# Rotating the residual with a centred matrix in the fourth norm of a two-layer transformer kernel

### What does this kernel compute?

```python
x = x + attn0(layernorm(x))          # 16 heads, causal
x = x + ffn0(layernorm(x))           # fp8 weights, 768 wide
x = x + attn1(layernorm(x))          # one head
x = x + ffn1(layernorm(x))
def ffn1(x):                         # 1024 wide
    x = fwht(x * SU_ug) / SCALE
    x_up = x @ W_up.T * (Wscale_ug[:INTER] * SCALE)
    x_gate = x @ W_gate.T * (Wscale_ug[INTER:] * SCALE)
    x = silu(x_gate) * x_up
    x = fwht(x * SU_dp) / SCALE
    return x @ W_down.T * (Wscale_dp * SCALE)
```

### What was edited?

The weights `ug` are no longer rotated; the eight `rotate_ug` and their copies by ScalarE are gone. Instead, ScalarE makes four signed copies of `had`, TensorE sums their columns, and VectorE subtracts the mean (`had_centred`); the resulting 256x256 matrix both centres and rotates. In the fourth norm TensorE transposes `x3` itself while VectorE still computes mean and variance, multiplies it with that matrix, and the factor of the norm is applied to the result, half by VectorE and half by ScalarE. Two more transposes and copies give `xs`.

The products `wvp` and `bvp` move from the third norm to the second, and `rotate_wd` from the fourth norm to the third, before GpSimd's scaling by the row, which now works on the rotated weights. Of the nine `fp8_top`, four go to the first attention's end (head pair 6), two to the first FFN, three to the second FFN. The first softmax of the second attention is scaled by ScalarE instead of VectorE. GpSimd's second and third `wd_lo` wait for the fourth norm. The selection of a core's own tokens by `own_ident` on TensorE stays.

```diff
 # TensorE
-            rotate_ug(0)
...
-            for n in range(1, 5):
-                rotate_ug(n)
-            pe.wait_ge(ug_done, 1)
+            pe.wait_ge(loaded_l1w, 16)
+            for n in range(KC):
+                mm = products(bank_t[:, n * D:(n + 1) * D], [
+                    (l1w[:, 4, k, n * P:(n + 1) * P], l1w[:, 3, k, :]) for k in range(KC)], start=n == 0, stop=n == 1)
+            mm.then_inc(wvp_ready, 1)
+            pe.wait_ge(own_done, 1)
+            products(bank_z[:, 0:D], [(bv_wide[:, k, :], l1w[:, 3, k, :]) for k in range(KC)]).then_inc(wvp_ready, 1)
+            pe.wait_ge(ones_f_ready, 1)
+            pe.wait_ge(had_signed, 1)
+            pe.wait_ge(late_added, NT)
+            products(bank_m[:, 0:D], [
+                (ones_f[:, :], signed_had[:, k, :, :].rearrange("p n m -> p (n m)")) for k in range(KC)])\
+                .then_inc(had_sums, 1)
...
-                if c == C0 + LAG - 2:
-                    rotate_ug(5)
...
-            for n in range(6, UG_TILES):
-                rotate_ug(n)
-            (wvp and bvp products)
+            pe.wait_ge(loaded_had, 16)
+            pe.wait_ge(bfly, 3)
+            for n in range(WD_TILES):
+                rotate_wd(n)
...
-            for n in range(WD_TILES - 1):
-                rotate_wd(n)
             keep_warm(bank_z, WARM_LN4)
-            pe.wait_ge(ln4_done, 1)
+            pe.wait_ge(x3_done, 1)
             for k in range(KC):
-                mm = nc.tensor.transpose(bank_s[k][:, 0:P], normed3[:, k * P:(k + 1) * P], ident[:, :])
-            mm.then_inc(ln4t_ready, 1)
-            rotate_wd(WD_TILES - 1)
+                mm = nc.tensor.transpose(bank_t[:, k * P:(k + 1) * P], x3[:, k * P:(k + 1) * P], ident[:, :])
+            mm.then_inc(x3t_ready, 1)
+            keep_warm(bank_z, 1)
+            pe.wait_ge(x3t_done, 1)
+            pe.wait_ge(had_centred, 1)
+            for n in range(KC):
+                products(bank_rot[n][:, 0:P], [(x3t[:, k, :], signed_had[:, k, n, :]) for k in range(KC)])\
+                    .then_inc(rotated_ready, 1)
+            keep_warm(bank_z, 1)
+            for k in range(KC):
+                pe.wait_ge((ln4_done, ln4_second)[k], 1)
+                mm = nc.tensor.transpose(bank_s[k][:, 0:P], rotated3[:, k * P:(k + 1) * P], ident[:, :])
+                mm.then_inc(ln4t_ready, 1)
 # ScalarE
+            act.wait_ge(x3t_ready, 1)
+            copy(x3t[:, :, :], two(bank_t[:, 0:D])).then_inc(x3t_done, 1)
+            wd_high(2)
+            act.wait_ge(rstd_done, 4)
+            act.wait_ge(rotated_ready, KC)
+            copy(rotated3[:, P:2 * P], bank_rot[1][:, 0:P], scale=nwt[:, 1, 0:1]).then_inc(ln4_second, 1)
+            act.wait_ge(ln4t_ready, 2)
+            copy(xs[:, 1, :], bank_s[1][:, 0:P]).then_inc(xs_done, 1)
 # VectorE, first attention, head pair 6
                     z_part(p - 1)
                     if p <= 5:
                         fp8_next()
+                    else:
+                        fp8_top(0)
+                        fp8_top(1)
...
                     proj_part(p + 1, 1)
                     if p <= 5:
                         fp8_next()
+                    else:
+                        fp8_top(2)
+                        fp8_top(3)
 # VectorE, second norm
             ln_lo(1)
+            v.wait_ge(had_sums, 1)
+            nc.vector.scalar_tensor_tensor(
+                out=signed_had[:, :, :, :].rearrange("p k n m -> p k (n m)"),
+                in0=bank_m[:, 0:D].unsqueeze(1).broadcast_to([P, KC, D]), scalar=-1.0 / D,
+                in1=signed_had[:, :, :, :].rearrange("p k n m -> p k (n m)"),
+                op0=ALU.mult, op1=ALU.add).then_inc(had_centred, 1)
 # VectorE, fourth norm
-            ln_apply(normed3[:, :], x3[:, :], 0).then_inc(ln4_done, 1)
-            fp8_top(7)
-            fp8_top(8)
-            v.wait_ge(first_done, 1)
-            for n, sign in enumerate((vec(V_SU + 1), su_neg[:, :])):
-                nc.vector.scalar_tensor_tensor(out=xs[:, 1 + n, :], in0=bank_s[1][:, 0:P], scalar=sign,
-                                               in1=xs[:, 0, :], op0=ALU.mult, op1=ALU.add).then_inc(xs_done, 1)
-            fp8_overflow()
+            v.wait_ge(rotated_ready, 1)
+            nc.vector.tensor_scalar(rotated3[:, 0:P], bank_rot[0][:, 0:P], nwt[:, 1, 0:1], None, ALU.mult)\
+                .then_inc(ln4_done, 1)
+            v.wait_ge(ln4t_ready, 1)
+            nc.vector.tensor_copy(xs[:, 0, :], bank_s[0][:, 0:P]).then_inc(xs_first, 1)
 # GpSimd
             for n in range(SPLIT1 // 2):
                 pool.wait_ge(wd_hi_done, n + 1)
+                if n == 1:
+                    pool.wait_ge(ln4_second, 1)
```

More of the change, by code:

```diff
@@ L46 @@
 UP_STEPS = 2 * KC * I0 // Q8_STEP
-UG_TILES = KC * 2 * I1 // 512
 SPLIT1 = 6
@@ L167, in build_program @@
         x3 = sb("x3", [P, D])
-        normed3 = sb("normed3", [P, D])
-        xs = sb("xs", [P, 1 + KC, P])
         own_ident = sb("own_ident", [P, NT, P])
+        rotated3 = sb("rotated3", [P, D])
+        xs = sb("xs", [P, KC, P])
+        signed_had = sb("signed_had", [P, KC, 2, P])
+        ones_f = sb("ones_f", [P, P])
+        x3t = sb("x3t", [P, KC, P])
         bv_wide = sb("bv_wide", [P, KC, P])
@@ L187, in build_program @@
         bank_fused = (bank_s[1], bank_t)
-        bank_ug = [bank_s[1], bank_z, bank_t] + bank_pj + [bank_t, bank_z, bank_pj[0]]
-        bank_wd = [bank_t, bank_o] + bank_pj
+        bank_rot = [bank_m, bank_pj[0]]
+        bank_wd = [bank_t, bank_z] + bank_pj
         bank_gu1 = [bank_z, bank_m] + bank_pj
@@ L216, in build_program @@
         down0_w = q8_all[:, 2 * KC * I0:Q8_COLS].rearrange("p (c m) -> p c m", c=C0)
-        ug_cols = ug[:, :, :, :, :].rearrange("p k c g m -> p (k c g m)")
         wd = wd_a
@@ L280, in build_program @@
         first_added = sem("first_added")
+        late_added = sem("late_added")
         q8_step = sem("q8_step")
@@ L287, in build_program @@
         bfly = sem("bfly")
-        ug_ready = sem("ug_ready")
-        ug_done = sem("ug_done")
+        had_signed = sem("had_signed")
+        ones_f_ready = sem("ones_f_ready")
+        had_sums = sem("had_sums")
+        had_centred = sem("had_centred")
+        wd_scaled = sem("wd_scaled")
+        x3_done = sem("x3_done")
+        x3t_ready = sem("x3t_ready")
+        x3t_done = sem("x3t_done")
+        rotated_ready = sem("rotated_ready")
+        xs_first = sem("xs_first")
         wd_ready = sem("wd_ready")
@@ L313, in build_program @@
         exp1_done = sem("exp1_done")
+        rinv1_done = sem("rinv1_done")
         norm1_done = sem("norm1_done")
@@ L324, in build_program @@
         ln4_done = sem("ln4_done")
+        ln4_second = sem("ln4_second")
+        rstd_done = sem("rstd_done")
         ln4t_ready = sem("ln4t_ready")
@@ L331, in build_program @@
         rows_scaled = sem("rows_scaled")
-        first_done = sem("first_done")
         gu1_ready = sem("gu1_ready")
@@ L515, in rotate_wd @@
             def rotate_wd(n):
-                pe.wait_ge(bfly, 4 + n)
                 nc.tensor.matmul(bank_wd[n][:, :], had[:, :],
@@ L519, in rotate_wd @@
                                  start=True, stop=True).then_inc(wd_ready, 1)
-            def rotate_ug(n):
-                nc.tensor.matmul(bank_ug[n][:, :], had[:, :], ug_cols[:, n * 512:(n + 1) * 512],
-                                 start=True, stop=True).then_inc(ug_ready, 1)
             pe.wait_ge(ones_ready, 1)
@@ L559, in _ @@
             attend(p - 1, 1)
-            pe.wait_ge(loaded_had, 16)
-            pe.wait_ge(loaded_ug, 16)
-            pe.wait_ge(max_done, 2 * PAIRS)
-            rotate_ug(0)
             turn(p, 0)
@@ L583, in gate_up @@
                     pe.wait_ge(fused_done, c - 3)
-                elif c == 0:
-                    pe.wait_ge(ug_done, 5)
+                elif c == 2:
+                    pe.wait_ge(wvp_done, 2)
                 elif c == 3:
-                    pe.wait_ge(q8_step, 2 * Q8_STEPS)
+                    pe.wait_ge(had_centred, 1)
                 bank = bank_gu[c % 4]
@@ L643, in _ @@
             mm.then_inc(xt_own_ready, 1)
-            pe.wait_ge(ug_done, UG_TILES)
-            pe.wait_ge(wvp_done, 2)
+            pe.wait_ge(wd_done, WD_TILES)
             def k_tile(n):
@@ L701, in _ @@
             products(bank_m[:, 0:D], [(pt1[:, 1, kt, :], vp[:, kt, :]) for kt in range(NT)]).then_inc(po_ready, 1)
-            for n in range(WD_TILES - 1):
-                rotate_wd(n)
             keep_warm(bank_z, WARM_LN4)
-            pe.wait_ge(ln4_done, 1)
+            pe.wait_ge(x3_done, 1)
             for k in range(KC):
-                mm = nc.tensor.transpose(bank_s[k][:, 0:P], normed3[:, k * P:(k + 1) * P], ident[:, :])
-            mm.then_inc(ln4t_ready, 1)
-            rotate_wd(WD_TILES - 1)
+                mm = nc.tensor.transpose(bank_t[:, k * P:(k + 1) * P], x3[:, k * P:(k + 1) * P], ident[:, :])
+            mm.then_inc(x3t_ready, 1)
```

(101 more changed lines are left out.)

### What did one profiled run look like?

How to read it: one execution, slowest core, us unless ns; L and a number is a source line. 1 busy time by engine, 2 the same in 40 slices (tenths; PEclk the granted TensorE clock), 3 DMA queues, 4 the chain that set the end, 5 groups by cost and what they waited for, 6 DMA issues and landing times.

```text
span 135.2 us, 2646 instructions; the slowest of 8 cores (133.4 to 135.2 us)
## 1 busy us (share of the span) xinstructions
PE 126.3 (93%) x891; PEld 108.7 (80%) x891; DVE 92.0 (68%) x298; ACT 89.1 (66%) x242; POOL 80.7 (60%) x89
## 2 busy tenths in 40 slices
PE   5889599989999999999999999989999999899992
PEld 2259298989999999999999979649977976438990
DVE  2543557786878969789787676674659568695641
ACT  3250955899898898888966586665575433798540
POOL 0073795669898778496689239649950796007300
DMA  4899999960799999940200000000000000000001
GB/s 97 197 245 285 363 324 332 332 244 2 242 286 304 324 305 313 365 199 5 78 2 2 5 0 0 0 0 0 5 0 0 0 0 0 0 0 7 0 0 39
DMA packets 4477, 16.57 MB, mean 123 GB/s; under 512 B 624, under 2 KB 1392, under 8 KB 3824
## 3 DMA queue, kind: packets, MB, share of 16 engines
q1 hardware_dynamic: 4464, 16.41, 38.6%
HBM read 16.28 MB, written 0.13 MB: 121 GB/s over the span
## 4 chain that ended last, share of the span: by engine, by line
PE 77%; DMA 7%; DVE 4%; ACT 3%; POOL 3%; SPq 2%; issue 2%; POOLq 0%; DVEq 0%
PE bank_pj L387 24%; PE bank_o L387 12%; DMA qkv_raw<-in_qkv 7%; PE bank_s L387 5%; PE bank_z L387 4%; PE bank_t L466 4%; PE bank_s L455 3%; PE bank_m L387 3%; PE bank_pj L594 3%; PE bank_pj L723 3%; PE bank_z L482 2%; PE bank_pj L523 2%; POOL wqkv_lo L1305 2%; PE bank_z L723 2%; PE bank_m L723 1%
## 5 line engine op out<-in xcount | busy, mean ns | idle before, releaser
L1305 POOL TENSOR_TENSOR wqkv_lo<-qkv_raw,wqkv_hi 128x512 fp32r<-128x512 f32 x24 | 30.4, 1288 | 16.9 <-ACT wqkv_hi L751 9.7
L1325 POOL TENSOR_SCALAR probn<-prob,rinv 128x128 f32<-128x128 f32 (+1 forms) x30 | 12.4, 426 | 10.7 <-DVE rinv L1072 10.6
L387 PE MATMUL bank_pj<-xt_hi,wqkv_hi 128*128 128x256 f32 x64 | 18.7, 300 | 0.0
L751 ACT ACTIVATE wqkv_hi<-qkv_raw 128x512 fp32r<-128x512 f32 x24 | 14.4, 625 | 6.2 <-DMA qkv_raw<-in_qkv 6.2
L805 ACT ACTIVATE prob<-prob,nbias 128x128 f32<-128x128 f32 (+1 forms) x32 | 14.3, 449 | 5.3 <-DVE nbias L1064 5.3
L387 PE MATMUL bank_pj<-xt_hi,wqkv_lo 128*128 128x256 f32 x64 | 17.6, 283 | 0.0
L387 PE MATMUL bank_pj<-xt_lo,wqkv_hi 128*128 128x256 f32 x64 | 17.6, 282 | 0.0
L1064 DVE CUSTOM_DVE_ANT_0 prob<-bank_s,mask_f 128x128 f32<-128x128 f32 (+1 forms) x32 | 10.0, 356 | 4.8 <-PE bank_s L387 4.3
L387 PEld LDWEIGHTS bank_pj<-xt_hi,wqkv_hi 128*128 128x128 f32 x64 | 12.1, 191 | 0.1
L387 PEld LDWEIGHTS bank_pj<-xt_lo,wqkv_hi 128*128 128x128 f32 x64 | 12.0, 191 | 0.0
L387 PEld LDWEIGHTS bank_pj<-xt_hi,wqkv_lo 128*128 128x128 f32 x64 | 12.0, 190 | 0.0
(11 more groups left out here) (284 smaller groups left out, 416.3 us busy)
## 6 DMA issues: line engine op xcount, KB each, us to landing
qkv_raw<-in_qkv SPq DMA_DIRECT2D x7, 768.0 KB, 13.5
q_raw<-in_q SPq DMA_DIRECT2D x2, 1152.0 KB, 10.7
wo_raw<-in_wo SPq DMA_DIRECT2D x8, 256.0 KB, 7.6
ug<-in_ug SPq DMA_DIRECT2D x1, 2048.0 KB, 12.1
l1w<-in_l1w SPq DMA_DIRECT2D x1, 1280.0 KB, 12.1
wd_a<-in_wd SPq DMA_DIRECT2D x1, 1024.0 KB, 14.0
qkv_raw<-in_qkv SPq DMA_DIRECT2D x3, 256.0 KB, 4.6
rows<-in_rows SPq DMA_DIRECT2D x1, 512.0 KB, 13.1
```

Source lines behind the costliest of these rows:

```text
L387: mm = nc.tensor.matmul(dst, lhs, rhs, start=start and n == 0, stop=stop and n == len(pairs) - 1)
L751: return nc.scalar.activation(dst, src, ACT.Copy, **kw)
L1305: return nc.gpsimd.tensor_tensor(dst, src, f32(hi), ALU.subtract)
L1325: a = nc.gpsimd.tensor_scalar(probn[:, u % 2, cs], prob[:, u % 2, cs], rinv[:, u, qt:qt + 1], 1.0, ALU.mult, ALU.mult)
```

### How fast was the old version?

| what | value |
|---|---|
| time, median of the runs | 136.62 us (lowest 136.32) |
| time of the profiled execution | 137.03 us |
| its span, slowest core (spans of the cores) | 135.2 us (133.4 to 135.2) |
| granted TensorE clock, every core | 1.000 |
| busy: TensorE matmul / VectorE / ScalarE / GpSimd | 93% / 68% / 66% / 60% |
| chain that ended last: TensorE / VectorE / DMA / ScalarE | 77% / 4% / 7% / 3% |

### What was expected?

The prediction took TensorE to carry the chain almost everywhere, with only the norms hanging on VectorE. Its terms summed to -1.55 us on 136.62, giving 135.1 us, between 133.6 and 136.5.

### Faster or slower?

The edit saved 0.53% of the run time.

The changed kernel takes 135.81 us (median; before 136.60 us over as many runs), a ratio of 0.9947 with a 95% interval of 0.9929 to 0.9966: 0.5% faster, some 0.7 us, where 1.5 us had been forecast. Its profiled execution took 135.66 us.

The account below looks back on a forecast made before the run.

Parts of the forecast that it names:

- The tiles don't come off as a sum, they fill waits: Whole kernel: nearly all of the eight tiles of 0.86 us (6.9 us of TensorE) fill waits that remain.
- First attention: End of first attention: two reductions costing 1.19 us meet 0.68 us of VectorE idle before the last maxima: +0.5 us.
- Second norm: Second norm: the moved products and the column sums take the 3.4 us of the four tiles: 0.
- First FFN's tail: First FFN's tail: the tile at 98.63 preceded products whose low part was ready at 99.03: about -0.45 us, not -0.86.
- Third norm: Third norm: four rotations of 0.86 us fill less than before, so the transposes follow the normalised tokens: -0.4 us.
- Fourth norm: Fourth norm: x3's transpose, copy and rotation fit beside the statistics, first FFN chunk ends near 122.1, not 123.30: about -1.2 us.
- Second attention and second FFN: Second attention stays with TensorE; second FFN takes three reductions into VectorE's gaps: 0.

### Why was the prediction too large?

Main cause of the measured outcome: the kernel gained 0.71 us because the fourth norm is shorter by 0.74 us, and the rest cancels. With the old form of the norm put back into the changed kernel (without a rotation), its two reductions with it, and TensorE given four unused tiles there, it took 1.0014 of the time of the kernel before, against 0.9947 with the new form, and from x3 to the first hidden unit 6.06 us against 5.32. How the 0.74 us divides between working on x3 beside the statistics and taking two reductions out of the norm wasn't tried; an estimate from the trace before gives the reductions at most 0.3 us, from ScalarE's half of `xs`, ready at 121.54, to VectorE's signed sums at 121.83. The eight tiles that the change takes off TensorE are worth 0.27 us of their 6.9: the kernel before without them, with twelve short unused products in the second norm, took 136.16 us against 136.51, and its stretches sum to 63.78 us against 64.05.

- "The tiles don't come off as a sum, they fill waits": held, as that run without the tiles shows.
- First attention: the forecast was that two reductions of fp8 weights to their maximum, put ahead of the last maxima, overrun VectorE's idle 0.68 us and give back 0.5 us, the first tile bringing nothing. Mechanism right, measured +0.34 us; with the reductions moved to the second attention the stretch was 16.84 us, that of the kernel before, instead of 17.18.
- Second norm, no change: held (0.00 and -0.01 us).
- First FFN's tail: -0.45 us was forecast, from the ready time of a low part (the remainder of a hidden chunk after its rounded high part, formed by VectorE; 99.03) against the time at which the products behind the tile started (99.49). Measured -0.13. This step failed: it took products that start after a wait to be as quick as products in a stream. Before, the first pair ended 0.70 us after its low part was ready; afterwards 0.57 us (98.74 to 99.31), since that pair takes 0.51 us from standstill against 0.24 in the stream. One tile put back into the tail cost 0.12 us, where the prediction's way of counting gives 0.45.
- Third norm: -0.4 us was forecast, with transposes that follow the tokens; measured -0.15. The same step. The tokens are ready at 104.71 and the transposes end at 105.20, 0.49 us later; before, with TensorE arriving from other work, it was 0.66 (105.13 to 105.79). All four transposes took 0.44 us in the stream; now the last two alone, which wait for the second half of the tokens, need the 0.49.
- Fourth norm: -1.2 us was forecast, from the factor to the end of the first FFN chunk 1.9 us instead of 3.1. Measured 2.37 us. The mechanism was right: transpose, copy and rotation of x3 run beside the statistics. Mis-sized were the hops: scaling, transpose, copy and hand-offs took 1.24 us, not 1.0 (the transpose 0.34 after its wait, not 0.2), and the first chunk took 1.13 us, not the 0.9 of a chunk in the stream. The trace before had the warning, since its first chunk took 1.16 us and the next one 0.89, which the prediction read past.
- Second attention and second FFN, no change: the first was 0.09 us shorter, and not through the moved reductions, since it was as short with four of them back in it. The softmax scaling now done by ScalarE is the likely source: it takes 0.51 us there against 0.63 by VectorE, and the two transposes behind it now end 0.36 us after the products ahead of them (110.75 to 111.11) instead of 0.48 (111.33 to 111.81). It wasn't tried alone. The second FFN's stretch is 0.14 us longer, and was also 0.13 us longer with the old norm put back, so the new norm doesn't cause it. Half of it is the earlier start of the first hidden unit, from which the stretch is counted; the other half comes at the end, where VectorE's last pass starts 0.10 us after TensorE's last product (131.14 to 131.24) instead of 0.03 (132.57 to 132.60). What delays it stays open.

In sum: forecast +0.5, 0, -0.45, -0.4, 0, -1.2; measured +0.34, -0.01, -0.13, -0.15, -0.09, -0.66 (fourth norm and second FFN together). The direction was right, the size twice too large, mostly through one habit: costing TensorE's work after a wait by its rate in a stream. The three forecast gains were too large by 1.11 us together (the last counted with the second FFN); that the total missed by 0.85 alone is luck, since the reductions cost less than forecast and the second attention gained something.

On that cost the Trainium skill, page "TensorE: Matmul & The Clock Gate", section "Single matmul latency", gives (398 + N)/2.4 ns as the latency of a single bf16 matmul at full clock, and "Back-to-back issue gap" N/2.4 + 2.5 ns as the gap from one to the next, weight loads left aside: for 128 columns 219 against 56 ns. An estimate by that page is thus 0.16 us for each start from standstill. The traces here agree in kind and show more, 0.24 us (1.13 against 0.89) and 0.27 us (0.51 against 0.24), for a chunk and for a pair of products, both in fp32; the measurement decides.

### What carries over to other kernels?

Work that fills a wait costs next to nothing, so taking it out brings next to nothing: 6.9 us of tiles were worth 0.27, once other work held TensorE's clock. What shortens such a kernel is the chain behind the wait; cost each hop of it by the rows of an instruction that started after a wait, not by its rate in a stream. And before moving small work into another engine's gap, compare it with the gap: 1.19 us put into 0.68 us of idle time ahead of a softmax took back 0.34 us, a third of the 1.04 us that the kernel gains with these reductions elsewhere.

### What did the hardware show that was not expected?

The fillers also held TensorE's clock. With the eight tiles taken out of the kernel before and nothing in their place, no product ran from 86 to 88 us on the slowest core, the granted clock fell to 0.50 (1.2 GHz) and was 1.00 again from 96 us on, well into the FFN; the kernel took 138.7 us, against 136.16 with twelve short unused products in that norm, so the fall cost 2.5 us, more than the whole change brought. The old fourth norm without its tiles showed the same: 139.5 us against 136.7 with them. The Trainium skill says in "TensorE: Matmul & The Clock Gate", section "Part 1: The HAM clock gate", that the throttled clock is the default and activity releases it. These traces agree, with 0.50 behind the stretch without a product and 1.00 again behind the FFN's first chunks. The changed kernel keeps its clock (0.999 to 1.000 on its cores): in its second norm the moved products stand where the tiles were, and in its fourth the transposes, the rotation of x3 and the warming products make 11 from 118 to 120 us on the slowest core, where the old norm without tiles had none.
